# A transformer block in 8-core SPMD: the opening reordered, the input rows in two transfers, and waits by tile and by half

## The chip, the cores and the metric
The kernel runs on all 8 cores of one Trainium2 chip (two dies, cores 0 to 3 and 4 to 7). The metric is the time on the device in microseconds, of the slowest core; the figure compared is the median of several runs. Every core does the same program on its own share of rows, and no core waits for another.

## The reference
Input `x` is (2, 1024, 256), the context `ctx` is (2, 64, 256), a condition vector per batch is (2, 256). Two layers follow each other:

```
# layer 0: cross attention, queries from x, keys and values from the context
xq  = (1 + scale_q) * norm(x)   + bias_q       # scale, bias = silu(cond) @ Wss_q + bss_q
xkv = (1 + scale_k) * norm(ctx) + bias_k       # silu(cond) @ Wss_kv + bss_kv
q = xq @ Wq + bq ;  k, v = split(xkv @ Wkv + bkv)
x = x + softmax(q k^T / sqrt(16)) v @ Wp + bp  # 16 heads of 16
# layer 1: self attention, cross attention, feed-forward, with two more adaptive norms
```

Everything is float32. Each core serves one batch and 256 of its 1024 rows in the end, but in layer 0 it computes all 1024 rows of its batch, since layer 1's self attention needs them all.

## The kernel before, in words
The program is written by hand for each engine: every engine has one instruction list that it works off in order, and semaphores tie the lists together. Nothing reorders across them. The 1024 rows are two chunks of 512 (`c` = 0, 1), each of four tiles of 128 rows (`QB` = 4). The 256 features are two halves of 128 (`DB` = 2, the index `d` or `o`).

The opening, up to the first scores, runs like this. SyncE issues all loads from one queue in the order: small constants, chunk 0 of x, the modulation weights of the queries (`w_ada[ADA_Q]`), `w_q0`, `w_ada[ADA_KV]`, `w_kv0`, a bias row, chunk 1 of x (L286), then weights needed later. TensorE runs filler products on a zeroed tile (`warm_up`, L596 to L599; one call of `warm_up(n)` is n products of 512 columns, each of which is two passes in the trace), transposes the context (L606), computes the modulation row (`modulation_rows`, L474), turns it (`modulation_turn`, L481), transposes chunk 0 (`turn_rows`, L501, banks `bank(c, d)`), computes the query products (`project`, L507), the context keys (L487) and the context values (L494), and then the first scores (`scores(0, i)`, L519, six products for a tile of rows, two banks each). `scores(c, i)` with i of 2 or more reuses the banks of tile i - 2, and so waits for the maximum of that tile.

VectorE norms the context (L1106), takes the statistics of chunk 0 (L1009, four tiles), aggregates them (L1013, L1016), centres the four tiles (`centre`, L994), adds the modulation biases (`modulation`, L1060 to L1065), modulates the turned context (L1120, L1123), takes the statistics of chunk 1, spreads the high part of the keys over the heads (`kbd`, L1079, two products), makes the low parts of the queries (`low_parts`, L1026), then the context values, a third modulation, the centring of chunk 1, and the maxima of the scores (`maximum`, L1034). GpSimd takes the inverse roots (L353) and spreads the low part of the keys (`spread_heads`, L373). ScalarE evicts the modulation rows (L1348), modulates the turned rows (`modulated`, L1304), rounds queries and keys to their high parts (`high`, L1310; L1340, L1344), copies the spread keys into the stack `kst` (L1372), and modulates chunk 1.

Between the producer of a tile and its reader one increment on the last tile releases all: `xh_ready` after four centred tiles, `kbd_high` and `kbd_low` after both halves. Ahead of its first product `scores` waits for both halves of `q_high`, `q_low`, `kbd_high` and `kbd_low`. `turn_rows` is shared by layer 0 (its chunks' first use) and by layer 1's norm (the second use).

Of the kernel before, what the change touches and what calls it, by code (L numbers as in the profile page):

```python
# [6 lines left out]
ALU = mybir.AluOpType  # L7
# [62 lines left out]
def build(nc, t, out):  # L70
    with ExitStack() as ctx:
# [95 lines left out]
        ada_in, x_in = sems("ada_in", 4), sems("x_in")  # L167
# [180 lines left out]
        def _(pool):  # L348
# [21 lines left out]
            def spread_heads(a, part, src, done):  # L370

                for o in range(DB):
                    last = nc.gpsimd.tensor_tensor(  # L373
                        kbd[:, a, part, o, :].rearrange("p (h k) -> p h k", k=LK),
                        src[:, o, :].unsqueeze(1).to_broadcast([P, HB, LK]),
                        head_mask.unsqueeze(2).to_broadcast([P, HB, LK]), ALU.mult)
                last.then_inc(done, 1)
# [34 lines left out]
            for c in range(NC):  # L412
                pool.wait_ge(xh_ready[c], 1)
                add_rows("L0_xcond_bp", c * QB, QB, xb_ready[c])
# [28 lines left out]
            pool.wait_ge(xh_ready[0], 2)  # L443
# [24 lines left out]
        def _(pe):  # L468
# [29 lines left out]
            def turn_rows(c):  # L498
                for d in range(DB):
                    for i in range(QB):  # L500
                        last = nc.tensor.transpose(bank(c, d)[:, i * P:(i + 1) * P],  # L501
                                                   xh[:, c * QB + i, d * P:(d + 1) * P], ident)
                    last.then_inc(xT_full[c], 1)

            def project(w, c, o, done):
                for d in range(DB):
                    last = nc.tensor.matmul(bank(c, 2 + o), w[:, d, o * P:(o + 1) * P],  # L507
                                            xT[:, d, c * CH:(c + 1) * CH], start=(d == 0), stop=(d == DB - 1))
                last.then_inc(done, 1)

            def scores(c, i):
                pe.wait_ge(q_high[c], DB)
                pe.wait_ge(q_low[c], DB)
# [3 lines left out]
                for d in range(DB):  # L517
                    for k, (l, r) in enumerate(PRODUCTS):
# [77 lines left out]
            def warm_up(n):  # L596

                for _ in range(n):
                    nc.tensor.matmul(ps[:, 0, :], xT[:, 0, 0:P], xT[:, 0, 0:CH], start=True, stop=True)  # L599

            warm_up(2)
# [7 lines left out]
            warm_up(1)  # L609
# [16 lines left out]
            project(w_q0, 0, 1, q_full[0])  # L626
# [3 lines left out]
            pe.wait_ge(kbd_high, 1)  # L630
            pe.wait_ge(kbd_low, 1)
# [5 lines left out]
            pe.wait_ge(xh_ready[1], 1)  # L637
            turn_rows(1)
# [47 lines left out]
            pe.wait_ge(xh_ready[0], 2)  # L686
            turn_rows(0)
# [12 lines left out]
            pe.wait_ge(xh_ready[1], 2)  # L700
# [834 lines left out]
```

## Time and profile before

| | |
|---|---|
| median of 3 runs | 185.68 us (185.54 to 186.56) |
| the profiled execution's own time | 185.42 us |
| its span (slowest of 8 cores) | 183.6 us (181.4 to 183.6) |
| TensorE busy | 171.4 us, 93% of the span |
| VectorE / ScalarE / GpSimd busy | 110.0 / 85.2 / 41.3 us |
| mean granted TensorE clock, by core | 0.981 to 1.000 |

The span of a core is the time from its first to its last instruction. A timeline row gives the start, the time until the last of the merged instructions ended, the engine, the line, the operation, output and inputs with their shapes, the count, and in brackets how long the engine sat idle before and what released it. The granted clock is what the throttle allowed TensorE, as a share of 2.4 GHz.

### The profile page before, as it was taken

What the parts mean: (1) busy time and instruction counts of PE and PEld (TensorE: products, weight loads), DVE (VectorE), ACT (ScalarE), POOL (GpSimd) and SP (SyncE); (2) the same over time, 40 slices, a digit from 0 to 9 for tenths busy, and PEclk for the clock granted to TensorE, in tenths of its full rate; (3) what the DMA queues carried; (4) which work ended last, traced back from release to release, by engine and by line L of the source; (5) the groups of instructions that cost most, each with busy time, mean ns of one, the idle gap of its engine ahead of it and who ended that gap; (6) DMA issues with size and microseconds to landing.
All of it is one profiled execution on the core that took longest, in us unless ns stands there. A gap on an engine that the chain in (4) does not pass through costs nothing.

```text
span 183.6 us, 3102 instructions; the slowest of 8 cores (181.4 to 183.6 us)
## 1 busy us (share of the span) xinstructions
PE 171.4 (93%) x1189; PEld 117.1 (64%) x1189; DVE 110.0 (60%) x256; ACT 85.2 (46%) x177; POOL 41.3 (22%) x53
## 2 busy tenths in 40 slices
PE   6598989999899999999989999999999999999994
PEld 2154466666686685658866455655556577778993
DVE  3634996355343747757987978789720028293680
ACT  5014594703443335424306466665779732701820
POOL 2220669400000202006696001000420072005000
PEclk9958999999999999999999999999999999999999
DMA  6999768795000000597947507200000000000001
GB/s 141 289 274 317 258 145 197 269 280 140 0 0 4 0 2 0 127 212 193 214 100 181 207 4 209 105 6 0 0 4 0 2 5 0 0 0 4 0 0 57
DMA packets 7455, 18.12 MB, mean 99 GB/s; under 512 B 1456, under 2 KB 2064, under 8 KB 6928
## 3 DMA queue, kind: packets, MB, share of 16 engines
q1 hardware_dynamic: 7072, 15.76, 31.8%
q0 software_dynamic: 288, 2.10, 3.3%
q8 instruction: 9, 0.15, 0.4%
q10 hardware_dynamic: 80, 0.07, 0.1%
q14 instruction: 6, 0.05, 0.1%
HBM read 9.75 MB, written 0.26 MB: 54 GB/s over the span
## 4 chain that ended last, share of the span: by engine, by line
PE 80%; DVE 11%; DMA 4%; issue 2%; ACT 1%; SPq 0%; DVEq 0%
PE ps L744 9%; PE ps L734 8%; PE ps L720 7%; PE ps L507 7%; PE ps L519 6%; DVE negmax_half L1172 5%; PE ps L963 4%; PE ps L575 4%; DMA w_ada<-in_w_ada 4%; PE ps L584 4%; PE ps L973 3%; PE ps L501 2%; PE ps L565 2%; PE ps L548 2%; PE ps L768 2%; PE ps L536 2%
## 5 line engine op out<-in xcount | busy, mean ns | idle before, releaser
L1172 DVE TENSOR_REDUCE negmax_half<-ps 128x1 f32<-128x512 f32 x64 | 40.0, 683 | 9.9 <-PE ps L720 9.5
L1437 ACT ACTIVATE probs<-ps 128x512 f32<-128x512 f32 x64 | 33.2, 605 | 13.1 <-PE ps L734 12.9
L720 PE MATMUL ps<-ka,qm 96*128 96x512 f32 x64 | 24.9, 451 | 0.6 <-issue 0.4
L734 PE MATMUL ps<-qm,ka 97*128 97x512 f32 x64 | 21.3, 422 | 0.0
L353 POOL TENSOR_TENSOR rstd<-spread,minus_half 128x4 f32<-128x4 f32 (+1 forms) x6 | 5.2, 867 | 53.2 <-DVE spread L1016 39.7
L744 PE MATMUL ps<-probs,w_ada 128*32 128x256 f32 x256 | 17.1, 385 | 0.0
L720 PEld LDWEIGHTS ps<-ka,qm 96*128 96x128 f32 x64 | 12.0, 188 | 7.4 <-DVE negmax_half L1172 4.2
L1320 ACT ACTIVATE probs<-ps 128x512 f32<-128x512 f32 x16 | 8.5, 599 | 13.2 <-PE ps L540 13.2
L734 PEld LDWEIGHTS ps<-qm,ka 97*128 97x128 f32 x64 | 10.7, 189 | 5.8 <-issue 3.3
L1034 DVE TENSOR_REDUCE negmax<-ps 128x16 f32<-128x1024 f32 x8 | 9.7, 1221 | 6.4 <-PE ps L519 6.1
L519 PE MATMUL ps<-kbd,qkT 128*128 128x512 f32 x48 | 12.1, 397 | 1.4 <-DVE qkT L1026 1.4
L519 PEld LDWEIGHTS ps<-kbd,qkT 128*128 128x128 f32 x48 | 8.7, 188 | 4.4 <-issue 2.7
L1310 ACT ACTIVATE qkT<-ps,small 128x512 fp32r<-128x512 f32 x8 | 5.5, 685 | 12.8 <-PE ps L507 12.8
L744 PEld LDWEIGHTS ps<-probs,w_ada 128*32 128x32 f32 x256 | 6.7, 109 | 6.8 <-ACT probs L1437 2.6
L367 POOL TENSOR_TENSOR x_tok<-x_tok,bc 128x512 f32<-128x512 f32 (+1 forms) x5 | 8.5, 1707 | 3.2 <-PE ps L762 2.6
L1304 ACT ACTIVATE xT<-ps,ada_b,ada_a 128x512 f32<-128x512 f32 x8 | 5.9, 772 | 5.7 <-PE ps L501 5.6
L1191 DVE RECIPROCAL rec_g<-ps 128x8 f32<-128x8 f32 x4 | 0.8, 208 | 12.3 <-PE ps L753 12.3
L599 PE MATMUL ps<-xT 128*128 128x512 f32 x8 | 6.8, 977 | 1.4 <-DVE xT L1092 1.4
L584 PE MATMUL ps<-w_sa,xT 128*128 128x256 f32 x32 | 8.2, 382 | 0.0
L428 POOL TENSOR_TENSOR w_ada<-w_ada,bc 128x256 f32<-128x256 f32 x8 | 5.7, 731 | 10.2 <-ACT w_ada L1331 10.2
L963 PE MATMUL ps<-w_kv,xT 128*128 128x128 f32 x64 | 7.6, 277 | 0.0
L575 PE MATMUL ps<-w_p,outT 128*128 128x256 f32 x32 | 7.6, 385 | 0.0
(173 smaller groups left out, 307.0 us busy)
## 6 DMA issues: line engine op xcount, KB each, us to landing
ka<-qkT SPq DMA_DIRECT2D x48, 128.0 KB, 2.4
w_ada<-in_w_ada SPq DMA_DIRECT2D x4, 512.0 KB, 7.7
qm<-probs SPq DMA_DIRECT2D x12, 128.0 KB, 2.3
x_tok<-in_x SPq DMA_DIRECT2D x2, 512.0 KB, 8.5
w_sa<-in_w_sa SPq DMA_DIRECT2D x1, 1024.0 KB, 15.1
w_ca<-in_w_ca SPq DMA_DIRECT2D x1, 1024.0 KB, 7.8
xT<-in_w POOLq DMA_DIRECT2D x1, 1024.0 KB, 6.2
xh<-in_w POOLq DMA_DIRECT2D x1, 1024.0 KB, 6.2
```

The costliest lines, as they stand in the source:

```text
L367: nc.gpsimd.tensor_tensor(rows, rows, bc[:, BROAD.index(name)].unsqueeze(1).to_broadcast([P, n, D]), ALU.add).then_inc(done, 1)
L507: last = nc.tensor.matmul(bank(c, 2 + o), w[:, d, o * P:(o + 1) * P], xT[:, d, c * CH:(c + 1) * CH], start=(d == 0), stop=(d == DB - 1))
L519: last = nc.tensor.matmul(bank(c, i % 2 * 2 + d), qkT[:, l, d, at:at + P], kbd[:, 0, r, d, :], start=(k == 0), stop=(k == len(PRODUCTS) - 1))
L575: last = nc.tensor.matmul(bank(c, 2 + i // 2)[:, i % 2 * D:(i % 2 + 1) * D], outT[:, d, at:at + P], w_p0[:, d, :], start=(d == 0), stop=(d ...
L584: last = nc.tensor.matmul(ps[:, SA_VALUE_BANKS[c][i // 2], i % 2 * D:(i % 2 + 1) * D], xT[:, d, at:at + P], w_sa[:, 2, d, :], start=(d == ...
L720: nc.tensor.matmul(job_bank(("scores", u)), qm[0:MAX_ROW, g, hp, s, i * P:(i + 1) * P], ka[0:MAX_ROW, 2 * g + s, h * CH:(h + 1) * CH], sta ...
L734: nc.tensor.matmul(ps[:, T_BANKS[u % len(T_BANKS)], :].rearrange("p (e n) -> p e n", e=2), ka[0:MAX_ROW + 1, 2 * g + s, kb * P:(kb + 1) * ...
L744: last = nc.tensor.matmul(ps[32 * j:32 * j + 32, PV_BANK, 0:OWN], v_grp[:, kb, g * HG + j, :], sa_probs[:, step % 4, j, :], start=(kb == 0 ...
L963: last = nc.tensor.matmul(ps[:, 2 * i + f // 4, f % 4 * P:(f % 4 + 1) * P], w_1[:, d, f * P:(f + 1) * P], x2T[:, d, i * P:(i + 1) * P], st ...
L1034: nc.vector.tensor_reduce(negmax[:, c, i, :], ps[:, k:k + 2, :].rearrange("p d (h k) -> p (d h) k", k=LK), AX.X, ALU.max, negate=True).the ...
L1172: nc.vector.tensor_reduce(negmax_half[:, h, g, n:n + 1], job_bank(("scores", u)), AX.X, ALU.max, negate=True).then_inc(sa_job_taken, 1)
L1437: nc.scalar.activation(to, ps[:, T_BANKS[u % len(T_BANKS)], :], ACT.Exp, scale=SCALE).then_inc(sa_exp_done, 1)
```

## The change
Five things in the opening, and what their semaphores pull along elsewhere:

- Chunk 0 of x is loaded by two transfers of 256 KB instead of one of 512 KB, with a semaphore each. Its statistics wait for each half on its own (`first_stats`).
- Filler products: 3 instead of 2 at the start, 2 and a half (of 256 columns) instead of 1 before the modulation row, and half a one instead of 1 after it.
- `xh_ready` counts tiles. `turn_rows` goes tile by tile, both halves of the features of one tile and then the next, with a wait for each tile; both `xT_full` increments come in the last tile. This holds for all four calls.
- The first query product is issued in halves: the product over the first half of the features goes ahead of `modulation_turn(1)`, and on ScalarE the eviction of the second modulation row stands between the two halves of `modulated`. The first half of the second query product goes ahead of the context keys.
- `kbd_high`, `kbd_low`, `q_high` and `q_low` are waited for by halves within the first scores. On VectorE the two writes of the modulated context come first and the two plain copies after their release; the first low part goes ahead of `context_keys`, and the aggregation of chunk 1 (`chunk_spreads(1, 0)`) goes behind the second low part.

```diff
-            sp.dma_start(x_tok[:, 0:QB], t["x"][0]).then_inc(x_in[0], 16)
+            for half, done in enumerate((x_in[0], x_half_in)):
+                sp.dma_start(x_tok[:, 2 * half:2 * half + 2], t["x"][0][:, 2 * half:2 * half + 2]).then_inc(done, 16)
...
-            def turn_rows(c):
-                for d in range(DB):
-                    for i in range(QB):
+            def turn_rows(c, k):
+                for i in range(QB):
+                    pe.wait_ge(xh_ready[c], k * QB + i + 1)
+                    for d in range(DB):
                         last = nc.tensor.transpose(bank(c, d)[:, i * P:(i + 1) * P],
                                                    xh[:, c * QB + i, d * P:(d + 1) * P], ident)
-                    last.then_inc(xT_full[c], 1)
+                        if i == QB - 1:
+                            last.then_inc(xT_full[c], 1)
...
             def scores(c, i):
-                pe.wait_ge(q_high[c], DB)
-                pe.wait_ge(q_low[c], DB)
                 if i >= 2:
                     pe.wait_ge(max_done[c], i - 1)
                 at = c * CH + i * P
                 for d in range(DB):
+                    if i == 0:
+                        pe.wait_ge(q_high[c], d + 1)
+                        pe.wait_ge(q_low[c], d + 1)
+                    if c == 0 and i == 0:
+                        pe.wait_ge(kbd_high, d + 1)
+                        pe.wait_ge(kbd_low, d + 1)
...
-            warm_up(2)
+            warm_up(3)
...
-            warm_up(1)
+            warm_up(2)
+            warm_up(1, CH // 2)
             pe.wait_ge(stems_ready, 1)
             modulation_rows(0)
             modulation_turn(0)
-            warm_up(1)
-
-
-            pe.wait_ge(xh_ready[0], 1)
-            turn_rows(0)
+            warm_up(1, CH // 2)
+
+
+            turn_rows(0, 0)
             modulation_rows(1)
+            pe.wait_ge(wq_in, 16)
+            pe.wait_ge(xT_ready[0], 1)
+            project_half(w_q0, 0, 0, 0)
             modulation_turn(1)
-            pe.wait_ge(wq_in, 16)
             pe.wait_ge(xT_ready[0], DB)
-            project(w_q0, 0, 0, q_full[0])
+            project_half(w_q0, 0, 0, 1).then_inc(q_full[0], 1)
+            project_half(w_q0, 0, 1, 0)
             pe.wait_ge(kv0_in, 16)
             pe.wait_ge(ctxT_ready, 1)
             context_keys(0)
-            project(w_q0, 0, 1, q_full[0])
+            project_half(w_q0, 0, 1, 1).then_inc(q_full[0], 1)
             modulation_rows(2)
             context_values(0)
             modulation_turn(2)
-            pe.wait_ge(kbd_high, 1)
-            pe.wait_ge(kbd_low, 1)
...
+            def first_stats(c):
+                for i in range(c * QB, (c + 1) * QB):
+                    if i == c * QB:
+                        dve.wait_ge(x_in[c], 16)
+                    if i == 2:
+                        dve.wait_ge(x_half_in, 16)
+                    last = nc.vector.bn_stats(stats[:, i, :], x_tok[:, i, :])
+                last.then_inc(ln_part[c], 1)
...
-            dve.wait_ge(x_in[0], 16)
+            first_stats(0)
             chunk_spreads(0, 0)
...
-            dve.wait_ge(x_in[1], 16)
-            chunk_spreads(1, 0)
+            first_stats(1)
+            low_parts(0, 0, "L0_xcond_bq", q_high[0], q_low[0])
             dve.wait_ge(const_in, 16)
             context_keys()
-            for o in range(DB):
-                low_parts(0, o, "L0_xcond_bq", q_high[0], q_low[0])
+            low_parts(0, 1, "L0_xcond_bq", q_high[0], q_low[0])
+            chunk_spreads(1, 0)
             context_values(0)
             modulation(2)
             chunk_centre(1, 0)
...
-            modulated(0, ADA_Q, 0)
+            modulated(0, ADA_Q, 0, (0,))
             take_modulation(1)
+            modulated(0, ADA_Q, 0, (1,))
             high(0, 0, "L0_xcond_bq", q_full[0], q_high[0])
```

## Rows read from the trace of the kernel before
**Rows 1.** The cores' spans and granted clocks: core 3, core 4, core 5.
```profile
core 3: 183.6 us, clock 0.981
core 4: 181.6 us, clock 1.000
core 5: 182.6 us, clock 1.000
```
**Rows 2.** Timeline of VectorE, the L1079 row of core 4, then of core 5.
```profile
17.57 2.43 DVE L1079 TENSOR_TENSOR kbd<-ktx_high,small 128x512 fp32r<-128x512 f32 x2 [0.21 <-ACT ktx_high L1344]
...
19.07 2.42 DVE L1079 TENSOR_TENSOR kbd<-ktx_high,small 128x512 fp32r<-128x512 f32 x2 [0.29 <-ACT ktx_high L1344]
```
**Rows 3.** Timeline of TensorE on core 3, the opening.
```profile
1.44 3.78 PE L599 MATMUL ps<-xT 128*128 128x512 f32 x4 [1.44 <-DVE xT L1092]
...
8.93 1.10 PE L474 MATMUL ps<-w_ada,stems 128*32 128x128 f32 x16 [1.54 <-DMA w_ada<-in_w_ada]
...
17.89 1.08 PE L487 MATMUL ps<-ctxT,w_kv 128*128 128x64 f32 x8
...
27.50 2.98 PE L519 MATMUL ps<-kbd,qkT 128*128 128x512 f32 x12
```
**Rows 4.** A stretch of 1 us, core 3: length, TensorE busy (count), granted clock, DMA share, GB/s.
```profile
9.00:10.00 1.00, 1.00 (x16) 0.50 1.05 260
```
**Rows 5.** Timeline of TensorE on core 0, the opening.
```profile
7.17 2.07 PE L599 MATMUL ps<-xT 128*128 128x512 f32 x2
9.17 1.10 PE L474 MATMUL ps<-w_ada,stems 128*32 128x128 f32 x16
...
10.87 1.02 PE L599 MATMUL ps<-xT 128*128 128x512 f32 x2
11.73 1.04 PE L501 MATMUL ps<-small,xh 128*128 128x128 f32 x8
...
16.20 1.08 PE L487 MATMUL ps<-ctxT,w_kv 128*128 128x64 f32 x8
```
**Rows 6.** Timeline of VectorE on core 3.
```profile
19.09 0.38 DVE L1013 BATCH_NORM_AGGREGATE mv<-stats 128x2 f32<-128x6 f32 x4
...
19.97 2.42 DVE L1079 TENSOR_TENSOR kbd<-ktx_high,small 128x512 fp32r<-128x512 f32 x2 [0.29 <-ACT ktx_high L1344]
22.32 1.40 DVE L1026 SCALAR_TENSOR_TENSOR qkT<-ps,small,qkT 128x512 fp32r<-128x512 f32 x2
...
24.49 1.37 DVE L994 TENSOR_SCALAR xh<-x_tok,mv,rstd 128x256 f32<-128x256 f32 x4
25.79 2.34 DVE L1034 TENSOR_REDUCE negmax<-ps 128x16 f32<-128x1024 f32 x2
```
**Rows 7.** Timeline of ScalarE on core 3.
```profile
22.43 5.12 ACT L1372 ACTIVATE kst<-kbd 32x256 fp32r<-32x256 f32 x12 [0.72 <-DVE kbd L1079]
...
28.17 1.43 ACT L1304 ACTIVATE xT<-ps,ada_b,ada_a 128x512 f32<-128x512 f32 x2
```
**Rows 8.** Timeline of GpSimd on core 3.
```profile
20.47 2.82 POOL L373 TENSOR_TENSOR kbd<-ktx_low,small 128x512 fp32r<-128x512 f32 x2
23.25 1.01 POOL L353 TENSOR_TENSOR rstd<-spread,minus_half 128x4 f32<-128x4 f32 x1
```
**Rows 9.** SyncE issues w_q (core 3), chunk 1 of x (core 3, then core 5).
```profile
2.10 0.43 SPq L282 DMA_DIRECT2D w_q<-in_w_q  x1
4.70 0.74 SPq L286 DMA_DIRECT2D x_tok<-in_x  x1
...
L286 SPq DMA_DIRECT2D x_tok<-in_x x1: 517/517/517, 5.1 to 5.1; - x1
```
**Rows 10.** Issue to landing, us: w_q on core 3, chunk 1 on core 3, on core 5.
```profile
w_q<-in_w_q SPq DMA_DIRECT2D x1, 256.0 KB, 7.4
...
DMA to landing us min/median/max: 11.3/11.3/11.3
...
DMA to landing us min/median/max: 11.6/11.6/11.6
```

More of the change, by code:

```diff
@@ L372, in spread_heads @@
                 for o in range(DB):
-                    last = nc.gpsimd.tensor_tensor(
+                    nc.gpsimd.tensor_tensor(
                         kbd[:, a, part, o, :].rearrange("p (h k) -> p h k", k=LK),
                         src[:, o, :].unsqueeze(1).to_broadcast([P, HB, LK]),
-                        head_mask.unsqueeze(2).to_broadcast([P, HB, LK]), ALU.mult)
-                last.then_inc(done, 1)
+                        head_mask.unsqueeze(2).to_broadcast([P, HB, LK]), ALU.mult).then_inc(done, 1)
             def low_context(a):
@@ L595, in _, with warm_up @@
             pe.wait_ge(blank_made, 1)
-            def warm_up(n):
+            def warm_up(n, cols=CH):
                 for _ in range(n):
-                    nc.tensor.matmul(ps[:, 0, :], xT[:, 0, 0:P], xT[:, 0, 0:CH], start=True, stop=True)
-            warm_up(2)
+                    nc.tensor.matmul(ps[:, 0, 0:cols], xT[:, 0, 0:P], xT[:, 0, 0:cols], start=True, stop=True)
+            warm_up(3)
             pe.wait_ge(const_in, 16)
@@ L993, in centre @@
                 for i in range(n):
-                    last = nc.vector.tensor_scalar(to[:, i, :], src[:, i, :], m[:, i, 0:1], r[:, i:i + 1],
-                                                   ALU.subtract, ALU.mult)
-                last.then_inc(done, 1)
+                    nc.vector.tensor_scalar(to[:, i, :], src[:, i, :], m[:, i, 0:1], r[:, i:i + 1],
+                                            ALU.subtract, ALU.mult).then_inc(done, 1)
             def chunk_stats(c, k):
@@ L1003, in chunk_stats @@
                 last.then_inc(ln_part[c], 1)
+            def first_stats(c):
[6 more added lines that the diff above has]
+                last.then_inc(ln_part[c], 1)
             def chunk_spreads(c, k):
                 rows = slice(c * QB, (c + 1) * QB)
-                if k == 0:
-                    for i in range(QB):
-                        last = nc.vector.bn_stats(stats[:, c * QB + i, :], x_tok[:, c * QB + i, :])
-                    last.then_inc(ln_part[c], 1)
                 dve.wait_ge(ln_part[c], 1 + 2 * k)
@@ L1078, in context_keys @@
                 for o in range(DB):
-                    last = nc.vector.tensor_tensor(
+                    nc.vector.tensor_tensor(
                         kbd[:, 0, 0, o, :].rearrange("p (h k) -> p h k", k=LK),
                         ktx_high[:, 0, o, :].bitcast(F32).unsqueeze(1).to_broadcast([P, HB, LK]),
-                        head_mask.unsqueeze(2).to_broadcast([P, HB, LK]), ALU.mult)
-                last.then_inc(kbd_high, 1)
+                        head_mask.unsqueeze(2).to_broadcast([P, HB, LK]), ALU.mult).then_inc(kbd_high, 1)
             def context_values(a):
@@ L1115, in _, with turned_context @@
             dve.wait_ge(ctxT_full, 1)
+            def turned_context(a, d):
+                return ps[:, CTX_BANK, (a * DB + d) * LK:(a * DB + d + 1) * LK].unsqueeze(1).to_broadcast([P, 2, LK])
             for d in range(DB):
[L1117 to L1126 removed]
+                last = nc.vector.tensor_scalar(ctxT[:, 0, d], turned_context(0, d), ada_a[:, ADA_KV, d:d + 1],
+                                               ada_b[:, ADA_KV, d:d + 1], ALU.mult, ALU.add)
+            last.then_inc(ctxT_ready, 1)
+            for d in range(DB):
+                last = nc.vector.tensor_copy(ctxT[:, 1, d], turned_context(1, d))
+            last.then_inc(ctxT_ready, 1)
+            first_stats(1)
+            low_parts(0, 0, "L0_xcond_bq", q_high[0], q_low[0])
             dve.wait_ge(const_in, 16)
             context_keys()
[L1129 to L1130 removed]
+            low_parts(0, 1, "L0_xcond_bq", q_high[0], q_low[0])
+            chunk_spreads(1, 0)
             context_values(0)
@@ L1300, in _, with modulated @@
         def _(act):
-            def modulated(c, n, k):
-                for d in range(DB):
+            def modulated(c, n, k, halves=range(DB)):
+                for d in halves:
                     act.wait_ge(xT_full[c], k * DB + d + 1)
```

34 lines of the change are left out of this document (13 added, 21 removed).

## The prediction
> **What bounds the kernel now.** I read the cores first. Every core works alone, so the time is that of the slowest, and it matters how each core's span comes about [rows 1]. Then I looked for a point in the opening after which all cores run alike. It is the start of the key spreading on VectorE (L1079), which I call K. Core 3: K = 19.97 and span 183.6, rest 163.6 [rows 1, 6]. Core 5: 19.07 and 182.6, rest 163.5; core 4: 17.57 and 181.6, rest 164.0 [rows 1, 2]. So a microsecond gained before K is a microsecond of the end, down to K near 18, below which about 0.4 us is lost again. The question is K of the slowest core, and whether the change shortens the rest.
>
> K waits for the rounded keys, 2.1 us after the context keys start on TensorE (core 3: 17.89 to 19.97 [rows 3, 6]). Ahead of that stands TensorE's own list, and here the cores differ by clock. On core 3 the fillers end early, TensorE waits 1.54 us for `w_ada` with the modulation row starting at 8.93 [rows 3], and just then the granted clock is 0.50, the 1.2 GHz level [rows 4]. On core 0 two filler passes take 2.07 us at 7.17 and 1.02 us at 10.87, and eight transposes 1.04 [rows 5]: the durations show the lower level first and then the higher. Core 0 reaches the context keys at 16.20, core 3 at 17.89 [rows 5, 3]. These 1.7 us are what keeping TensorE busy can bring on the late cores.
>
> **The change, part by part, up to K.** *Fillers.* The four passes at the start take 3.78 us from 1.44 [rows 3], a pitch of 0.85 us at the lower level and half of that, 0.43, at the higher. Now six passes run to 6.9 at the latest, the context transposes follow (0.4 to 0.6), and then five pass lengths. TensorE works without a stop from 1.44 on, so I take it that the higher level is there by about 8.3 (core 0 gained it during its unbroken work from 7.17 to 10.3). Then the fillers end between 8.6 and 10.1; I take 9.5. Against core 0's start of the modulation row at 9.17 that is 0.35 us later; the row itself falls from 1.10 to about 0.66, and the half filler behind the turn from 0.86 to 0.43. With 0.43 for the eviction and 0.17 for the turn, transposes start at 9.5 + 0.66 + 0.43 + 0.17 + 0.45 = 11.2 (core 0 before: 11.73 [rows 5]). On core 3, whose weights land at 8.8, it is about 10.6.
>
> *Transposes by tile.* Both `xT_full` increments come in the last tile, so ScalarE may start after the seventh transpose instead of the fourth: 0.4 us later where the rows are long there, nothing where rows arrive one by one.
>
> *First query product by halves.* From the start of the transposes to the context keys core 0 needed 16.20 - 11.73 = 4.47 us [rows 5]. Now: transposes 1.04, then ScalarE's first modulated half until 0.85 after them, half a product 0.9, the turn 0.15, two halves 1.7: 4.7 us. The halves only change places: `modulation_turn(1)` now stands behind a half product, and ScalarE's early eviction wins what this costs. Context keys: 11.2 + 4.7 = 15.9 (core 3: 15.3), rounded keys 2.1 us later: 18.0 (17.4). On this path alone core 3 gains 2.5 us.
>
> *VectorE ahead of K.* It now must do the statistics of chunk 1 (1.4 us; four tiles) and the first low part (0.7, half of 1.40 [rows 6]) before L1079, and the statistics wait for chunk 1's landing: core 3, 4.70 + 11.3 = 16.0; core 5, 5.1 + 11.6 = 16.7 [rows 9, 10]. Before, this landing was covered by the later keys (K was 3 to 4 us behind it with 2 us of work). The cover is gone: K cannot be before landing + 2.1 + 0.05, that is 18.2 on core 3 and 18.85 on core 5. **This is what is late next.** The slowest K falls from 19.97 to 18.85: -1.1 us; if core 5's later landing is chance, 18.25 and -1.7.
>
> *x in two transfers.* One more issue of 0.4 us on SyncE moves every later issue; the queue is backed up (11.3 us from issue to landing [rows 10]), which hides it, and costs up to 0.4 us per load where it is not. The first half lands earlier, the second not; centred rows gain at most 0.7 us (two of four statistics), and TensorE, busy with fillers until 11.2, hardly needs it. I take 0 for it, and +0.4 as its bad end, through chunk 1's landing. The Trainium skill, page "DMA: Bandwidth & Descriptors", puts about 2.0 us of fixed cost on each DMA (table of the two cost components) and asks for batches of 1 MiB (section "Bandwidth"); were this cost paid in line, chunk 1 would land 2 us later and the sum come to about 186 instead. The trace has w_q landing at 2.10 + 7.4 = 9.5 against 8.8 for the larger load ahead of it [rows 9, 10, 3], 0.7 us apart, so in this queue it overlaps.
>
> **The rest, behind K.** *Finer waits.* By halves, the first three score products can start at K + 1.25 and the next three when the second low part is there, K + 2.42 + 0.7 = K + 3.1. Scores 0 and 1 then end at K + 5.4 instead of K + 6.9 (core 3: 23.86 + 3.0): 1.5 us earlier. GpSimd's low keys start from the rounded keys and need 0.5 + 2.82 us [rows 8]; they now run before K by 0.2 to 0.8 us, so done by K + 3.2: no bound beyond that.
> But scores 2 waits for maximum 0, and VectorE works in order: keys 2.42, second low part 0.7, then the aggregation moved in here, 0.6 (19.09 to 19.67 [rows 6]), then context values and modulation 0.9 beside GpSimd's root of 1.01 [rows 8], which starts only at K + 3.75 and ends at K + 4.85. Centring 1.3 to K + 6.2, maximum 1.17 to K + 7.4. Before, centring ran 24.49 to 25.79 and the two maxima from there, with scores 2 starting at 27.50 = K + 7.53 [rows 6, 3]. So scores 2 starts at K + 7.45: 0.1 us gained of 1.5. The 1.5 us turn into stops of TensorE. After it ScalarE is in time: the key stack starts at both halves, K + 2.46 as before, takes 5.12, and chunk 1 is modulated by K + 9.65 [rows 7], against products wanted at K + 10.2.
> *Later uses of the tile order* (layer 1): ScalarE's first half 0.35 us later; before chunk 1's products of layer 1 it has 0.55 us to spare: 0, at worst 0.1.
>
> **Sum.** 183.6 - 1.1 (K) - 0.1 = 182.4 us of span on core 5, plus 185.42 - 183.6 = 1.8: 184.2 us for an execution like the profiled one. The median shown is 0.26 above that execution, so 184.4; between core 5's bound and the 183.8 that the others would give I take **184.3 us**.
>
> **Rivals.**
> *The finer waits pay.* If VectorE got through earlier than I count (aggregation beside the root's wait, landing earlier), part of the 1.5 us reaches the end: 182.8 to 183.7. For it: TensorE's work is the kernel's 93%, and that work moves forward. Against it: the list of VectorE above. Chance 0.17.
> *The landing or the stops give it back.* Chunk 1 lands up to 1 us later with the extra transfer, or the opening's slowest core is another in each execution, so that only 0.2 to 0.7 us remain: 184.8 to 186.5. Chance 0.17. That the change does not do what it says (the clock as low as before on the late cores) gives about 185.5 and belongs here.
> *Slower: the fillers themselves.* If the higher level comes later than 8.3 on any core, the five added pass lengths cost 0.85 each: end of fillers 11.8, transposes at 13.8 with the slow row and half filler, keys at 18.5 and K at 20.6 or more, 0.6 to 1.6 us above 19.97: 186.3 to 187.5. It decides from transposes starting at 13.15 (13.15 + 4.7 + 2.1 = 19.95). For it: core 0 worked 3.78 us from 1.44 and still had slow passes at 7.17 [rows 5]. Against it: there TensorE stood still between. The same size results if the clock falls in the new stops behind K. Chance 0.12.
>
> **Numbers.** My forecast has 0.54 (183.7 to 184.8). The range reaches half into both neighbours: 182.9 to 185.9. A measurement of this kernel can tell 0.5%, 0.93 us, from no change: faster means below 184.75. Faster 0.7, same 0.19, slower 0.11.
>
> **What would show it.** Right: granted clock 1.00 on all cores from 8.5 on; L474 near 0.66; context keys near 15.3 to 16.2; on VectorE the statistics of chunk 1 waiting for a DMA at about 16, L1079 at 18.2 to 18.9; the first scores at K + 1.25 in two pieces; scores 2 at K + 7.4 waiting for a maximum. Wrong: L1079 following ScalarE's rounded keys at once, or scores 2 well before K + 7; fillers that end after 10.5.

## The result, and the profile after

| | before | after |
|---|---|---|
| median, timed beside each other | 186.15 us | 184.99 us |
| ratio, 95% interval | | 0.9938 (0.9918 to 0.9959) |
| profiled execution: time, span | 185.42, 183.6 us | 185.8, 184.0 us |
| TensorE busy | 171.4 us, 93% | 172.0 us, 93% |
| core executions with a mean granted clock under 0.993 | 220 of 592 | 10 of 152 |

The change saves 1.16 us of 186.15; the forecast was 184.3 us, 1.38 less than 185.68. Executions in which some cores run at a clock near 0.83 or 0.85 and that take some 10% longer (one of these 20), and others over 1.5% above the fastest of their kernel, are left out of ratios and counts but not, unless said, of medians in us. The profiled execution of the changed kernel is one of its longer ones. Of the 19 executions compared, 8 have a core with a clock under 0.993 and a median of 185.6 us; the other 11 have 184.6. The view of the cores shows which kind was profiled (core, span, mean granted clock); core 3 answers to [rows 1]:

```profile
core 1: 183.0 us, clock 1.000
...
core 3: 181.7 us, clock 1.000
core 4: 181.3 us, clock 1.000
core 5: 182.5 us, clock 1.000
...
core 7: 184.0 us, clock 0.991
```

Core 3 fell from 183.6 to 181.7 and has its full clock. Core 7 makes the time. Timeline of TensorE on core 3, which answers to [rows 3]:

```profile
1.45 5.49 PE L609 MATMUL ps<-xT 128*128 128x512 f32 x6 [1.45 <-DVE xT L1103]
...
7.48 2.47 PE L609 MATMUL ps<-xT 128*128 128x512 f32 x6
9.88 0.66 PE L474 MATMUL ps<-w_ada,stems 128*32 128x128 f32 x16
...
11.57 1.04 PE L502 MATMUL ps<-small,xh 128*128 128x128 f32 x8
...
13.53 1.10 PE L509 MATMUL ps<-xT,w_q 128*128 128x512 f32 x2 [0.32 <-ACT xT L1317]
...
16.29 1.00 PE L487 MATMUL ps<-ctxT,w_kv 128*128 128x64 f32 x8
...
20.32 0.93 PE L529 MATMUL ps<-kbd,qkT 128*128 128x512 f32 x3 [0.35 <-POOL kbd L374]
21.77 2.32 PE L529 MATMUL ps<-kbd,qkT 128*128 128x512 f32 x9 [0.52 <-POOL kbd L374]
...
25.59 3.06 PE L529 MATMUL ps<-kbd,qkT 128*128 128x512 f32 x12 [0.63 <-DVE negmax L1046]
```

The wait of 1.54 us ahead of the modulation row is gone, and the row takes 0.66 instead of 1.10 us. Context keys start at 16.29 against 17.89. The first scores come in two pieces, and the next ones wait for VectorE's maximum. Timeline of VectorE on core 3, for [rows 6]:

```profile
16.40 1.41 DVE L1018 BATCH_NORM_STATS2 stats<-x_tok 128x6 f32<-128x256 f32 x4
17.72 0.73 DVE L1038 SCALAR_TENSOR_TENSOR qkT<-ps,small,qkT 128x512 fp32r<-128x512 f32 x1
18.38 2.34 DVE L1091 TENSOR_TENSOR kbd<-ktx_high,small 128x512 fp32r<-128x512 f32 x2
```

K, the start of the key spreading, is 18.38, and the rest of the span behind it 163.3 us. GpSimd's part of the spreading starts at K + 0.42:

```profile
18.80 2.82 POOL L374 TENSOR_TENSOR kbd<-ktx_low,small 128x512 fp32r<-128x512 f32 x2
```

Now the slowest core. Timeline of TensorE on core 7, up to the context keys:

```profile
1.44 4.24 PE L609 MATMUL ps<-xT 128*128 128x512 f32 x6 [1.44 <-DVE xT L1103]
7.72 0.45 PE L616 MATMUL ps<-small,ctx_hat 64*128 64x64 f32 x2 [2.04 <-DVE ctx_hat L1117]
...
8.31 3.79 PE L609 MATMUL ps<-xT 128*128 128x512 f32 x6
12.03 0.67 PE L474 MATMUL ps<-w_ada,stems 128*32 128x128 f32 x16
...
13.72 1.04 PE L502 MATMUL ps<-small,xh 128*128 128x128 f32 x8
...
18.43 1.00 PE L487 MATMUL ps<-ctxT,w_kv 128*128 128x64 f32 x8
```

A stretch of it (length, TensorE busy and count, granted clock, DMA share, GB/s), and VectorE's wait for the context and its key spreading on the same core:

```profile
8.00:9.00 1.00, 1.00 (x5) 0.50 1.03 297
```

```profile
4.90 0.42 DVE L991 BATCH_NORM_STATS2 ctx_stats<-ctx_tok 64x6 f32<-64x256 f32 x1 [3.52 <-DMA ctx_tok<-in_ctx]
...
20.44 2.43 DVE L1091 TENSOR_TENSOR kbd<-ktx_high,small 128x512 fp32r<-128x512 f32 x2
```

The context lands at 4.9 us here and at 3.1 to 3.7 on the seven others. TensorE ran out of fillers at 5.7, stood still for 2.04 us, and the granted clock fell to 0.50, the 1.2 GHz level, so that the next six passes took 3.79 us instead of core 3's 2.47. Two things make this stop: the late context, and fillers that end early. The first six passes took 4.24 us here and 5.49 on core 3; at core 3's pace they would have lasted to 6.9 and left, by my estimate, a stop of 0.8 us. The chain that ended last on this core begins with the context's transfer (start, length, what):

```profile
0.72 4.16 DMA ctx_tok<-in_ctx
```

K is 20.44 on core 7, at most 18.86 on the others.

### The profile page after: what moved, and what is told of

Same layout as the page of the kernel before. It is cut to its first block, busy times and chain, and to the rows that moved or that the text cites. A ratio compares the mean times of both kernels' runs of the same rounds, so it can differ in the third digit from the quotient of the medians.

```text
span 184.0 us, 3112 instructions; the slowest of 8 cores (181.0 to 184.0 us)
## 1 busy us (share of the span) xinstructions
PE 172.0 (93%) x1195; PEld 117.5 (64%) x1195; DVE 110.0 (60%) x256; ACT 85.1 (46%) x177; POOL 41.2 (22%) x53
## 4 chain that ended last, share of the span: by engine, by line
PE 78%; DVE 12%; POOL 3%; DMA 2%; ACT 2%; issue 2%; POOLq 0%
PE ps L752 9%; PE ps L742 8%; PE ps L509 7%; PE ps L728 7%; DVE negmax_half L1185 5%; PE ps L529 5%; PE ps L971 4%; PE ps L585 4%; PE ps L594 4%; PE ps L981 3%; DMA ctx_tok<-in_ctx 2%; PE ps L609 2%; PE ps L575 2%; PE ps L558 2%; PE ps L776 2%; PE ps L546 2%
## 5 line engine op out<-in xcount | busy, mean ns | idle before, releaser
L1333 ACT ACTIVATE probs<-ps 128x512 f32<-128x512 f32 x16 | 8.5, 598 | 13.2 <-PE ps L550 13.2
L609 PE MATMUL ps<-xT 128*128 128x512 f32 (+1 forms) x14 | 8.6, 763 | 1.4 <-DVE xT L1103 1.4
L509 PE MATMUL ps<-xT,w_q 128*128 128x512 f32 x16 | 7.8, 600 | 0.3 <-ACT xT L1317 0.3
L1038 DVE SCALAR_TENSOR_TENSOR qkT<-ps,small,qkT 128x512 fp32r<-128x512 f32 x8 | 5.9, 744 | 3.0 <-ACT qkT L1323 3.0
```

What stands on the lines that cost most here:

```text
L509: return nc.tensor.matmul(bank(c, 2 + o), w[:, d, o * P:(o + 1) * P], xT[:, d, c * CH:(c + 1) * CH], start=(d == 0), stop=(d == DB - 1))
L609: nc.tensor.matmul(ps[:, 0, 0:cols], xT[:, 0, 0:P], xT[:, 0, 0:cols], start=True, stop=True)
L1333: nc.scalar.activation(probs[:, p, :], ps[:, WEIGHT_BANKS[c][p], :], ACT.Exp, scale=SCALE).then_inc(exp_done[c], 1)
```

## The experiments

Ratios are against the kernel before on the same chip, with the 95% interval. "Landing" is the mean over the eight cores of the time at which the queries' modulation weights are there. "Low clock" counts core executions with a mean granted clock under 0.993 (the 220 of 592 for the kernel before are from the executions timed beside the experiments). K and landing are from one profiled execution each. All ratios are within 2% of 1; where the intervals of two kernels overlap, their order is not settled.

| kernel | what it is | ratio | landing | slowest K | low clock |
|---|---|---|---|---|---|
| changed kernel | | 0.9938 (0.9918-0.9959) | 9.2 | 20.44 | 10 of 152 |
| a1_old_fillers | changed, fillers of before | 1.0034 (1.0010-1.0059) | 9.5 | 21.89 | 40 of 96 |
| a2_fillers_alone | before, new fillers | 0.9949 (0.9919-0.9978) | 8.7 | 18.87 | 8 of 96 |
| a3_whole_waits | changed, whole waits | 0.9944 (0.9912-0.9976) | 9.7 | 20.70 | 25 of 80 |
| a4_one_transfer | changed, x in one transfer | 0.9892 (0.9844-0.9939) | 8.8 | 19.30 | 1 of 48 |
| b1_chunk1_earlier | a4, chunk 1 one place earlier | 0.9885 (0.9862-0.9908) | 8.7 | 18.54 | 0 of 40 |
| b2_context_behind | a4, context transposes later | 0.9934 (0.9906-0.9961) | 8.5 | 19.24 | 19 of 88 |
| b3_halves_first | a4, old order of transposes | 0.9952 (0.9924-0.9980) | 8.4 | 20.36 | 5 of 88 |
| b4_whole_waits_one | a4, whole waits | 0.9950 (0.9929-0.9972) | 8.8 | 18.50 | 25 of 80 |
| c1_changed_again | changed kernel | none | 9.4 | 20.35 | - |
| c2_chunk1_again | b1 again | 0.9892 (0.9855-0.9929) | 8.7 | 18.24 | 1 of 40 |
| c3_aggregate_early | b1, aggregation earlier | 0.9964 (0.9935-0.9993) | 8.7 | 19.02 | 14 of 88 |
| c4_fillers_two_transfers | before, fillers, two transfers | 0.9982 (0.9953-1.0010) | 9.2 | 19.34 | 13 of 80 |

### The fillers: taken out, and alone

`a1_old_fillers`, against the changed kernel:

```diff
-            warm_up(3)
+            warm_up(2)
...
-            warm_up(2)
-            warm_up(1, CH // 2)
+            warm_up(1)
             pe.wait_ge(stems_ready, 1)
...
-            warm_up(1, CH // 2)
+            warm_up(1)
```

> The changed kernel with the filler products of before (2, 1 and 1 of 512 columns), everything else as changed. My theory (the fillers win most of the time, by keeping the higher clock on the cores that lost it): about 0.8 to 1.3 us slower than the changed kernel, 185.8 to 186.3 against a kernel before of 186.0; in the trace at least one core with the transposes of chunk 0 at the lower level (eight in 1.9 us) and a granted clock of 0.5 near 9 us. Rival (the gain lies in the finer waits and the new order of VectorE): at most 0.3 us slower than the changed kernel, 185.0 to 185.3.

Measured: 186.63 us, 0.3% slower than before, and 0.3 us above the expected range. Timeline of TensorE on its slowest core, core 2:

```profile
1.44 3.78 PE L609 MATMUL ps<-xT 128*128 128x512 f32 x4 [1.44 <-DVE xT L1102]
7.17 0.30 PE L616 MATMUL ps<-small,ctx_hat 64*128 64x64 f32 x2 [1.95 <-DVE ctx_hat L1116]
...
10.91 1.10 PE L474 MATMUL ps<-w_ada,stems 128*32 128x128 f32 x16 [2.25 <-DMA w_ada<-in_w_ada]
...
14.40 1.91 PE L502 MATMUL ps<-small,xh 128*128 128x128 f32 x8
```

TensorE waits 2.25 us for the weights, and behind it the modulation row takes 1.10 and even the transposes 1.91 us, at a granted clock of 0.50. Without its fillers the change makes the kernel slower (the interval begins at 1.0010).

`a2_fillers_alone` is the kernel before with the fillers of the change (the `warm_up` lines of the diff ahead of the prediction, and nothing else).

> The kernel before with nothing but the new filler products (3; 2 and a half; half a one). My theory: K, the start of L1079 on VectorE, falls on the slowest core by about as much as in the changed kernel, since there TensorE's list bounds it and not VectorE's; 184.8 to 185.4, most of the gain of the whole change. Rival (the rest of the change is needed for it): within 0.3 us of the kernel before, 185.8 to 186.3.

Measured: 185.12 us. All cores show a clock of 0.999 or more in the profiled execution, and the slowest K is 18.87. The rest behind K stays 163.5 to 164.1. As far as the intervals can tell, the fillers alone bring what the whole change brings.

### The finer waits

`a3_whole_waits`, against the changed kernel:

```diff
-                        pe.wait_ge(q_high[c], d + 1)
-                        pe.wait_ge(q_low[c], d + 1)
+                        pe.wait_ge(q_high[c], DB)
+                        pe.wait_ge(q_low[c], DB)
...
-                        pe.wait_ge(kbd_high, d + 1)
-                        pe.wait_ge(kbd_low, d + 1)
+                        pe.wait_ge(kbd_high, DB)
+                        pe.wait_ge(kbd_low, DB)
```

> The changed kernel, but the first scores wait for both halves of the queries and of the spread keys before their first product. My theory (scores 2 waits for VectorE's maximum in either case): scores 0 and 1 start about 1.9 us later and end about 0.9 us later, but scores 2 starts at K + 7.4 as before and the time is the same within 0.15 us. Rival (the finer waits pay): 0.7 to 1.5 us slower.

The time is that of the changed kernel (0.9944 against 0.9938), but cores 3 and 7 have a rest of 164.8 and 164.4 behind K. Core 2 has the slowest K, 20.70, for another reason: the queries' weights land at 11.0 there, TensorE waits 1.79 us for them, and the transposes behind it take 1.75 us. Timeline of TensorE, first on core 3 and then on core 1:

```profile
21.98 4.58 PE L529 MATMUL ps<-kbd,qkT 128*128 128x512 f32 x12 [2.36 <-DVE qkT L1038]
...
27.19 3.00 PE L529 MATMUL ps<-kbd,qkT 128*128 128x512 f32 x12
...
21.58 3.00 PE L529 MATMUL ps<-kbd,qkT 128*128 128x512 f32 x12 [1.80 <-POOL kbd L374]
```

The granted clock of core 3 in these 2 us (columns as above):

```profile
22.00:24.00 2.00, 2.00 (x5) 0.53 0.82 224
```

In one stop of 2.36 us ahead of the scores the clock falls, and the twelve products behind it take 4.58 us instead of 3.00. Core 1 has a stop of 1.80 and keeps its clock. In the kernel before this stop was 1.35 or 1.36 us on every core:

```profile
23.86 3.01 PE L519 MATMUL ps<-kbd,qkT 128*128 128x512 f32 x12 [1.35 <-DVE qkT L1026]
```

By halves, in the changed kernel, it is two stops of 0.35 and 0.52 on six cores, and of 0.47 to 0.61 and 1.02 on cores 1 and 6.

`b4_whole_waits_one` is the same edit with chunk 0 in one transfer.

> The changed kernel with chunk 0 in one transfer and whole waits ahead of the first scores. The kernel with two transfers and whole waits showed a single stop of 2.0 to 2.4 us before the scores, and on two cores the granted clock at 0.5 behind it. Theory now: the finer waits win nothing at scores 2 but split this stop, and keep the clock; so here some cores again run the first twelve score products in 4.6 instead of 3.0 us, and the median is 0.3 to 0.9 us above the kernel with one transfer, 184.7 to 185.3. Rival (no effect at all, as my prediction said): 184.3 to 184.5 and 3.0 us on every core.

Measured: 0.9950, with the clock lost on four of the eight cores and a rest of 164.3 to 164.5 on each of them. Core 1, timeline of TensorE:

```profile
21.34 4.59 PE L528 MATMUL ps<-kbd,qkT 128*128 128x512 f32 x12 [1.81 <-POOL kbd L373]
```

So after a stop of 1.8 us the clock is kept on one core and lost on another; in this same execution cores 4 and 7 both stop for 1.80 us, and only core 7 loses it. In both kernels with whole waits a third of the core executions has a low clock, against 1 in 48 for `a4_one_transfer` and 10 in 152 for the changed kernel. What the finer waits bring is this clock. The difference in time is 0.6% with one transfer, by medians whose intervals just touch, and none that can be measured with two. That another core, slow from the opening, sets the end there fits core 2 above; no run isolates it.

### x in one transfer, and in two

`a4_one_transfer`, against the changed kernel:

```diff
-            for half, done in enumerate((x_in[0], x_half_in)):
-                sp.dma_start(x_tok[:, 2 * half:2 * half + 2], t["x"][0][:, 2 * half:2 * half + 2]).then_inc(done, 16)
+            sp.dma_start(x_tok[:, 0:QB], t["x"][0]).then_inc(x_in[0], 16)
...
-                    if i == 2:
-                        dve.wait_ge(x_half_in, 16)
```

> The changed kernel with chunk 0 of x in one transfer again. My theory: the centred rows come up to 0.7 us later on the cores where the statistics waited, but TensorE is still at its fillers; the time is the same within 0.3 us. Rival (the extra transfer delays the loads behind it, chunk 1 of x among them): 0.3 to 0.5 us faster, with chunk 1 landing 0.3 us earlier. Other rival (rows in halves are part of the gain): 0.3 to 0.7 us slower.

Measured: 184.41 us, 0.9892, with landings of 8.8 and 15.8 (chunk 1) against 9.2 and 16.5. By the medians that is the rival of a later landing, not my own expectation of the same time.

`c4_fillers_two_transfers` does the reverse: the kernel before with the new fillers, and chunk 0 in two transfers.

> The kernel before with the new fillers, and chunk 0 of x in two transfers with a semaphore each. My theory: the second transfer delays every load behind it by 0.5 to 0.8 us (query modulation weights at 9.2 to 9.5 in the mean of the cores instead of 8.7), which this kernel feels where they come last: 0.2 to 0.6 us slower than with the fillers alone, 185.3 to 185.7. Rival (the transfers cost nothing, the landings differed by chance): 185.0 to 185.2 and weights at 8.7.

Measured: 0.9982 against 0.9949 for `a2_fillers_alone`. The intervals of either pair overlap, so neither settles the time, but both point the same way, and the landings do settle their part. In the five profiled executions with two transfers the queries' weights land at 9.2 to 9.7 (mean 9.4), in the nine with one, the kernel before among them, at 8.4 to 8.8 (mean 8.7). The second transfer delays these weights by about 0.7 us, and chunk 1 by 0.55 (means of 16.3 and 15.8, where it is issued behind the bias row). Its issue costs less: SyncE's timeline on core 0 has the issue of these weights behind those of x, first before and then after.

```profile
1.18 0.41 SPq L280 DMA_DIRECT2D x_tok<-in_x  x1
1.63 0.43 SPq L281 DMA_DIRECT2D w_ada<-in_w_ada  x1
```

```profile
1.19 0.88 SPq L281 DMA_DIRECT2D x_tok<-in_x  x2
2.12 0.43 SPq L282 DMA_DIRECT2D w_ada<-in_w_ada  x1
```

The issue moves by 0.49 us. The other 0.2 us comes between issue and landing.

### Chunk 1 one place earlier

`b1_chunk1_earlier`, and the same kernel on another chip as `c2_chunk1_again`, against `a4_one_transfer`:

```diff
-            sp.dma_start(bc[:, 0, :], t["bc"][0:D].partition_broadcast(P)).then_inc(bv_in, 16)
             sp.dma_start(x_tok[:, QB:TB], t["x"][1]).then_inc(x_in[1], 16)
+            sp.dma_start(bc[:, 0, :], t["bc"][0:D].partition_broadcast(P)).then_inc(bv_in, 16)
```

> The changed kernel with chunk 0 of x in one transfer, and chunk 1 issued ahead of the bias row of 128 KB instead of behind it. My theory (K waits for chunk 1's landing plus 2.1 us): chunk 1 lands 0.5 to 0.9 us earlier, K falls by 0.1 to 0.4 us until the rounded keys bound it, and the time with it, 184.0 to 184.3 where the kernel with one transfer had 184.4. Rival (K is bound by the keys alone): chunk 1 lands earlier and K and the time stay.

> The kernel with one transfer for chunk 0 and chunk 1 ahead of the bias row, a second time. My theory (the second transfer and the late chunk 1 are what the change loses): 183.8 to 184.3, 0.7 to 1.0 us below the changed kernel, and faster than it beyond the intervals. Rival (its first result was chance, of few runs): 184.6 to 185.2, as the changed kernel.

Measured: 183.98 us (0.9885), and 183.82 us in the five executions compared of the second (0.9892). Chunk 1 lands at 15.15 and 14.7 instead of 15.8, K is at most 18.54 and 18.24, and the rest is 163.2 to 163.9 as always. VectorE of core 5 in `b1_chunk1_earlier`, whose span is 180.5:

```profile
15.07 1.39 DVE L1015 BATCH_NORM_STATS2 stats<-x_tok 128x6 f32<-128x256 f32 x4
16.38 0.73 DVE L1035 SCALAR_TENSOR_TENSOR qkT<-ps,small,qkT 128x512 fp32r<-128x512 f32 x1
17.07 2.43 DVE L1088 TENSOR_TENSOR kbd<-ktx_high,small 128x512 fp32r<-128x512 f32 x2
```

With chunk 1 there at 13.9 the statistics follow TensorE's path and no transfer; the bound by the landing is gone here and on six other cores, while on core 7, where chunk 1 lands at 16.3, it is still there. Both runs are faster than the kernel before. Against the changed kernel (0.9918 to 0.9959) the first interval lies below, the second (to 0.9929) overlaps it, so the expectation for the second was met only in the median. Against `a4_one_transfer` (0.9892) no gain in time can be measured; what the earlier landing changes for certain is K.

### The context's transposes later

`b2_context_behind`, against `a4_one_transfer`: a late context should hold up fewer things.

```diff
             warm_up(3)
             pe.wait_ge(const_in, 16)
+            warm_up(2)
+            warm_up(1, CH // 2)
+            pe.wait_ge(stems_ready, 1)
+            modulation_rows(0)
+            modulation_turn(0)
             pe.wait_ge(ctx_hat_ready, 1)
...
-            warm_up(2)
-            warm_up(1, CH // 2)
-            pe.wait_ge(stems_ready, 1)
-            modulation_rows(0)
-            modulation_turn(0)
-            warm_up(1, CH // 2)
```

> The changed kernel with chunk 0 in one transfer, and the context's transposes moved behind the first modulation row, in place of the half filler there, so that no filler waits for the context. My theory (what is left of slow cores comes from a context that lands late, which stops TensorE behind the first six passes and takes the clock): no core shows six fillers in 3.8 us or a granted clock of 0.5 near 9 us; median the same or 0.2 to 0.4 us faster than with one transfer, 184.0 to 184.4, and the highest run under 185.2. Rival (the context is rarely late enough): the same median and spread as with one transfer.

That failed: 0.9934, and 19 of 88 core executions with a low clock, against 1 of 48. Timeline of TensorE on core 6:

```profile
1.44 6.57 PE L608 MATMUL ps<-xT 128*128 128x512 f32 x12 [1.44 <-DVE xT L1099]
8.92 0.67 PE L473 MATMUL ps<-w_ada,stems 128*32 128x128 f32 x16 [0.91 <-DMA w_ada<-in_w_ada]
...
11.22 1.86 PE L501 MATMUL ps<-small,xh 128*128 128x128 f32 x8 [0.51 <-DVE xh L1000]
13.01 1.10 PE L473 MATMUL ps<-w_ada,stems 128*32 128x128 f32 x16
```

In one piece the fillers end at 8.0, and the stops of 0.91, 0.40 and 0.51 us that follow lose the clock: 1.86 us for the transposes. The stop had only been moved. I also left out the half filler behind the turn here, so the run doesn't say what that one alone is worth.

### The order of the transposes

`b3_halves_first`, against `a4_one_transfer`: one wait for all four tiles, and one half of the features after the other, as before.

```diff
-                for i in range(QB):
-                    pe.wait_ge(xh_ready[c], k * QB + i + 1)
-                    for d in range(DB):
+                pe.wait_ge(xh_ready[c], (k + 1) * QB)
+                for d in range(DB):
+                    for i in range(QB):
...
-                        if i == QB - 1:
-                            last.then_inc(xT_full[c], 1)
+                    last.then_inc(xT_full[c], 1)
```

> The changed kernel with chunk 0 in one transfer and the old order of the transposes (four tiles of one half, then of the other, one wait for the whole chunk). My theory: the rows are there when TensorE comes on most cores, so the tile order wins nothing and delays ScalarE by 0.35 us; here ScalarE's first half starts 0.35 us earlier after the transposes begin, the context keys come up to 0.3 us earlier, and the time stays within 0.2 us because chunk 1's landing bounds K. Rival (release by tiles is part of the gain): 0.3 us or more slower.

ScalarE's earlier start shows. TensorE on core 0 goes from the transposes at 11.28 to the first half product at 12.91 without a wait; in `a4_one_transfer` it went from 11.14 to 13.09, the last 0.32 us of it a wait for ScalarE. The order by tile costs these 0.3 us there, of which 0.16 are left at the context keys (4.71 us from the transposes instead of 4.55). But the single wait costs more where the rows are late. Core 4 of `b3_halves_first`, timeline of TensorE:

```profile
12.38 1.71 PE L501 MATMUL ps<-small,xh 128*128 128x128 f32 x8 [1.39 <-DVE xh L1000]
14.02 1.10 PE L473 MATMUL ps<-w_ada,stems 128*32 128x128 f32 x16
```

A stop of 1.39 us, a granted clock of 0.50 from 14 us on, K at 20.36. Whether this alone makes the 0.9952, the intervals don't settle; cores 3 and 6 had stops of 0.96 us or more and kept their clock.

### The aggregation ahead of the spreading

`c3_aggregate_early`, against `b1_chunk1_earlier`: GpSimd's root could start before K, and scores 2 come earlier.

```diff
             first_stats(1)
+            chunk_spreads(1, 0)
             low_parts(0, 0, "L0_xcond_bq", q_high[0], q_low[0])
...
             low_parts(0, 1, "L0_xcond_bq", q_high[0], q_low[0])
-            chunk_spreads(1, 0)
```

> The same, with the aggregation of chunk 1 directly behind its statistics on VectorE again, ahead of the spread keys. My theory (scores 2 waits for VectorE's list behind K: keys, low part, aggregation, centring, maximum): scores 2 comes 0.5 to 0.6 us earlier after K, rest of the span about 162.9 instead of 163.4; K rises by 0 to 0.6 us where chunk 1 lands late; together 183.6 to 184.2. Rival (scores 2 is bound by something else behind K, so the aggregation costs nothing there): rest 163.4 as before, and only K rises, 184.0 to 184.6.

That failed too: 0.9964. VectorE of core 0 here, then its GpSimd:

```profile
18.01 2.98 DVE L1088 TENSOR_TENSOR kbd<-ktx_high,small 128x512 fp32r<-128x512 f32 x2
```

```profile
17.95 2.49 POOL L373 TENSOR_TENSOR kbd<-ktx_low,small 128x512 fp32r<-128x512 f32 x2
```

On all eight cores VectorE's two products now start 0.06 to 0.11 us behind GpSimd's and take 2.93 to 2.98 us. In `b1_chunk1_earlier` they start 0.5 us ahead of them and take 2.43. Scores 2 start at K + 6.99 (core 1) instead of K + 7.28, but K came 0.6 us later behind the context keys, and TensorE's stops grew (1.02 instead of 0.52 us ahead of the second piece; core 0 lost its clock there).

### The changed kernel once more

`c1_changed_again` is the changed kernel, unchanged.

> The changed kernel itself, to stand beside the others of this group on one chip: 184.8 to 185.3 us against a kernel before of 186.0, weights of the query modulation landing at about 9.2 us in the mean of the cores and chunk 1 at 16.5.

Only one execution can be compared, with 185.65 us, so there is no ratio. Again one core is slow, but by another transfer. Core 6, timeline of TensorE and a stretch of it:

```profile
6.41 2.42 PE L609 MATMUL ps<-xT 128*128 128x512 f32 x6
10.51 0.67 PE L474 MATMUL ps<-w_ada,stems 128*32 128x128 f32 x16 [1.68 <-DMA w_ada<-in_w_ada]
...
12.65 1.92 PE L502 MATMUL ps<-small,xh 128*128 128x128 f32 x8
```

```profile
12.00:13.00 1.00, 1.00 (x5) 0.50 1.00 269
```

The context is there at 3.3, but the queries' weights land at 10.4, 1.0 us after the mean. The fillers, at the higher clock early, had ended at 8.8. TensorE stands still for 1.68 us, the clock falls, the transposes take 1.92 us, and K is 20.35, the span 183.8; the other seven have K of 17.80 to 18.98. On core 2 the context lands at 4.5: a stop of 0.74 us, clock kept, K 18.35. So a late context is one way to lose the clock and late weights are another, and the weights are what the second transfer delays. Whether this makes the changed kernel's 10 of 152 against the 2 of 128 in `a4_one_transfer`, `b1_chunk1_earlier` and `c2_chunk1_again` together (3 of 136 with one longer execution of `b1_chunk1_earlier`), no run isolates.

## Why the prediction came out as it did

**The number.** The saving came out at 1.16 us where 1.38 was forecast. The time itself, 184.99, is 0.7 above the forecast of 184.3, partly since the kernel before was timed at 186.15 this time and not at 185.68. As a time it lies in the range that I gave to a rival, "the landing or the stops give it back" (184.8 to 186.5, chance 0.17), and that rival's mechanism, a later landing and another slowest core in each execution, is in the traces.

**K as the hinge held.** The rest behind K was 163.2 to 164.1 after. In the experiments it was 164.3 to 164.8 on the seven cores where the clock fell in the scores, and 163.0 to 164.3 on all others. That 0.4 us is lost again below a K of 18 was read from core 4 alone and is wrong: core 6 of the kernel before has K 17.76 and a rest of 163.6, core 5 of `b1_chunk1_earlier` 17.07 and 163.4. Between the profiled executions K of core 3 fell by 1.6 us and its span by 1.9.

**The fillers** gave the gain, by the mechanism named: without them 1.0034, alone 0.9949. On core 3 they end at 9.95 (taken: 9.5), the row takes 0.66, transposes start at 11.57 (11.2), and from there to the context keys it is 4.72 us (4.7). What failed is the sentence "TensorE works without a stop from 1.44 on". On the seven other cores it holds up to the modulation row but for waits of at most 0.32 us. On core 7 the context landed at 4.9, the fillers ended at 12.1, past the 10.5 that I had named as a sign of being wrong, and the times are those of the rival with the cold clock, nearly to the digit: transposes 13.72 (13.8), context keys 18.43 (18.5), K 20.44 (20.6 or more). The delay that this rival priced exists, but its cause is a stop, not a clock that rises late. A clock under 0.993 is on one or two cores in 8 of 19 executions; of those I have the trace of one, and of `c1_changed_again`, where the stop was for the weights. So in the profiled execution the slowest core is not core 5, on which the sum stood, but this one. The executions without such a core have a median of 184.6, those with one 185.6.

**VectorE ahead of K** is what is late next, but on fewer cores than I had it: on core 3 the statistics start at 16.40, 0.1 us behind the landing, and K is landing + 2.08 (2.1), but also context keys + 2.09, so both paths end together. VectorE waits for the transfer on cores 0, 1 and 6 (0.21, 0.57 and 0.62 us). On core 5 K is 18.73 (taken 18.85) because TensorE waits 1.42 us for the keys' modulation weights. An earlier landing gave an earlier K (`b1_chunk1_earlier`).

**x in two transfers is the step that failed.** I took 0, with 0.4 us as the bad end, on the grounds that a backed-up queue hides the issue. It cost 0.7 us of landing on the weights and 0.55 on chunk 1, more than the bad end, and 0.3 to 0.5% of the time by the medians of `a4_one_transfer` and `c4_fillers_two_transfers`, whose intervals don't settle it. In the changed kernel TensorE waits 0.21 us for the queries' weights on core 0, and on core 5 those of the keys land at 13.2. The rival with the later landing, which had it "up to 1 us later", had this right. The Trainium skill, page "DMA: Bandwidth & Descriptors" (table of the two cost components), has about 2.0 us of fixed cost for each transfer, fitted to transfers issued from GpSimd; here SyncE issues them. Paid in line it would have put chunk 1 near 17.8, by estimate from the 15.8 with one transfer; these runs show 0.55 to 0.7 us, 0.49 of it the issue, so most of such a cost overlaps in this queue.

**The finer waits**: the first scores start at K + 1.94, not K + 1.25, as they wait for GpSimd's low keys, which I had ahead of K and which start at K + 0.42; scores 0 and 1 end at K + 5.71 (taken 5.4) and scores 2 start at K + 7.21 (7.45, before 7.53), held by the maximum as written. The saving on the path is 0.3 us at most, and on average the rest fell by 0.1 (163.66 to 163.56), and with one transfer by 0.3 (163.4 in `a4_one_transfer` and `b1_chunk1_earlier`). I held that new stops behind K could lose the clock. It is the other way round: without the finer waits the changed order has one stop of 1.8 to 2.4 us there and loses it on some cores. Their worth as a guard was in no step of mine. Nor was that of the release by tiles, which I costed at its 0.4 us of ScalarE only; that it guards the clock rests on one core of `b3_halves_first`.

That the saving came within 0.2 us of the forecast although these sizes were off is luck: the misses have opposite signs, as I argue without having shown it. The transfers and the stops that lose the clock take time from the change, and against that the kernel before loses its clock on 220 of 592 core executions, so that its slowest core is on the median a little worse than the one I summed from.

## What to carry to other kernels

Where a cold clock is dear, find for each stop of TensorE in the opening the latest transfer that could lengthen it, on every core, and put the fillers so that no single stop is long, counting with their length at the higher clock, since they end earlier on a core whose clock rises early; several waits that split one stop do the same as fillers. Splitting a transfer for an earlier first half delays all that is queued behind it, and by more than its issue: look at what lands next, not only at what lands first. And compare all cores over several executions, since here one or two cores of eight had lost the clock in nearly half of them, and of the two profiled executions of this kernel each was decided by a different late transfer.

## What the runs showed of the hardware that I had not expected

**Two spreading engines.** VectorE's products of two inputs in memory depend on when GpSimd's start beside them. Duration of one product (min, median, max in ns, first and last start), by the lines of the trace; VectorE on core 1 of the changed kernel, where GpSimd starts first, and then on core 7, where it starts 0.5 us later:

```profile
L1091 DVE TENSOR_TENSOR kbd<-ktx_high,small x2: 1481/1504/1526, 18.9 to 20.3; 128x512 fp32r<-128x512 f32 x2
...
L1091 DVE TENSOR_TENSOR kbd<-ktx_high,small x2: 980/1253/1526, 20.4 to 21.3; 128x512 fp32r<-128x512 f32 x2
```

A product begun ahead of GpSimd's takes 0.98 us, one beside it 1.48 to 1.53. In the changed kernel cores 1 and 6 have the bad order (GpSimd 0.11 and 0.16 us ahead), and on the other six VectorE is 0.25 to 0.52 us ahead. The Trainium skill, page "SBUF — State Buffer", section "SBUF: two separate sides", calls the shared port pair an exclusive lock: who starts first keeps it for the whole instruction and the other fully blocks. The trace agrees that the order decides, and not that the loser stands still. GpSimd's first product starts at 18.75 on core 1, and the shortest takes 1.04 us, so by that rule VectorE's first could not have ended before 19.8 + 0.98 = 20.8, an estimate from these rows; its second begins at 20.3.

**The clock is lost in less than I thought.** Stops of 1.39, 1.68, 1.81, 2.04 and 2.36 us were followed by a granted clock of 0.50; so were three stops of 0.91, 0.40 and 0.51 us in a row. Stops of 1.80 us and of 1.35 us were not, on other cores. The length of a stop alone does not decide it in these rows.

**Landings scatter by core and execution.** The queries' modulation weights land between 7.6 and 10.2 us over the cores of one execution of `a4_one_transfer`, and the context's between 3.0 and 4.9 over all. What remains open is why a core's context or weights land late; no run here changed the context's transfer. A late context alone does not decide it either: core 4 of `b1_chunk1_earlier` has it at 4.6, a stop of 1.37 us, and keeps its clock.
